# Loading the first head group of a causal attention chunk by chunk, behind the stores of its queries and keys

**Profile.** How to read it: one execution, slowest core, us unless ns; L and a number is a source line. 1 busy time by engine, 2 the same in 40 slices (tenths; PEclk the granted TensorE clock), 3 DMA queues, 4 the chain that set the end, 5 groups by cost and what they waited for, 6 DMA issues and landing times.

```text
span 831.3 us, 12185 instructions
## 1 busy us (share of the span) xinstructions
PE 717.1 (86%) x4454; PEld 353.2 (42%) x4454; DVE 601.5 (72%) x1377; ACT 435.9 (52%) x827; POOL 151.7 (18%) x204
## 2 busy tenths in 40 slices
PE   5639989999999999999999999599799999832990
PEld 3512322233334333343333333345567777721780
DVE  6639889988888999888996753648795676750333
ACT  2501446576776666666667777233355556301530
POOL 5700000100003111010110112201130003254442
PEclk9855699999999999999999999889899999955995
DMA  5669600000430002500000000500000000002105
GB/s 129 151 120 135 161 1 1 1 2 1 59 57 2 2 1 40 76 1 1 2 2 0 2 1 1 227 1 1 1 1 1 1 2 27 11 16 66 32 27 165
DMA packets 30223, 31.66 MB, mean 38 GB/s; under 512 B 3892, under 2 KB 26492, under 8 KB 29892
## 3 DMA queue, kind: packets, MB, share of 16 engines
q1 hardware_dynamic: 28372, 28.35, 15.9%
q0 software_dynamic: 1792, 2.54, 1.0%
HBM read 20.64 MB, written 11.12 MB: 38 GB/s over the span
## 4 chain that ended last, share of the span: by engine, by line
PE 69%; DVE 19%; DMA 4%; issue 3%; ACT 2%; SPq 2%; POOL 1%; POOLq 0%; DVEq 0%; ACTq 0%
PE ps L1235 66%; DVE tmax L904 8%; SPq L373 2%; DMA QS<-qk_parts_dram 2%; DVE stats L801 1%; DVE KS L1058 1%; POOL slot_in_dram L595 1%; DVE nrm L815 1%; DVE QS L922 1%; PE ps L1326 1%; DMA KS<-picked_dram 1%; ACT pT L672 1%; DVE mv L806 1%; PE ps L1595 1%; DVE pT L1006 0%
## 5 line engine op out<-in xcount | busy, mean ns | idle before, releaser
L904 DVE TENSOR_REDUCE tmax<-ps 128x1 f32<-128x512 f32 (+3 forms) x640 | 349.1, 603 | 69.7 <-PE ps L1235 67.3
L672 ACT ACTIVATE pT<-ps 128x512 f32<-128x512 f32 (+3 forms) x640 | 298.5, 537 | 187.0 <-PE ps L1235 184.6
L1235 PE MATMUL ps<-KS,QS 96*128 96x512 bf16 (+3 forms) x640 | 228.3, 370 | 27.6 <-DMA QS<-qk_parts_dram 18.2
L1235 PE MATMUL ps<-QS,KS 104*128 104x512 bf16 (+3 forms) x640 | 221.8, 354 | 3.3 <-ACT pT L672 1.6
L1235 PE MATMUL ps<-pT,Vg 128*32 128x512 f32 (+3 forms) x1280 | 151.3, 545 | 0.4 <-ACT pT L672 0.2
L1235 PEld LDWEIGHTS ps<-KS,QS 96*128 96x128 bf16 x640 | 63.5, 99 | 178.8 <-DVE tmax L904 132.2
L573 POOL TENSOR_SCALAR_AFFINE_SELECT pT<-pT 128x512 f32<-128x512 f32 x64 | 40.8, 637 | 418.5 <-ACT pT L672 418.5
L1235 PEld LDWEIGHTS ps<-QS,KS 104*128 104x128 bf16 x640 | 62.6, 99 | 72.1 <-ACT pT L672 32.0
L1235 PE MATMUL ps<-hT,pfold 128*128 128x512 f32 x128 | 60.1, 592 | 0.0
L743 ACT ACTIVATE KS<-ps 128x1024 f32<-128x1024 f32 x32 | 32.8, 1024 | 51.3 <-PE ps L1235 51.3
L1235 PE MATMUL ps<-causal,identb 128*128 128x128 bf16 x256 | 59.7, 234 | 0.0
(11 more groups left out here) (200 smaller groups left out, 671.8 us busy)
## 6 DMA issues: line engine op xcount, KB each, us to landing
QS<-in_L_ffn_w_dram SPq DMA_DIRECT2D x2, 2048.0 KB, 10.1
KS<-qk_parts_dram SPq DMA_DIRECT2D x9, 384.0 KB
qk_parts_dram<-shared SPq DMA_DIRECT2D x24, 128.0 KB, 2.5
picked_dram<-zeros SPq DMA_DIRECT2D x1, 2048.0 KB, 22.3
KS<-picked_dram SPq DMA_DIRECT2D x8, 256.0 KB, 4.7
QS<-qk_parts_dram SPq DMA_DIRECT2D x6, 256.0 KB
slot_in_dram<-zeros SPq DMA_DIRECT2D x1, 1320.0 KB, 17.1
QS<-qk_parts_dram SPq DMA_DIRECT2D x3, 384.0 KB
```

The costliest lines, as they stand in the source:

```text
L672: act.activation(pT[:, u % 3, j, off:CW], ps[:, n % 3, off:CW], ACT.Exp, scale=SCALE)\
L904: dve.tensor_reduce(tmax[:, it % 2, HG * qi + j, kc:kc + 1], ps[:, 3 + a % 3, 0:w], AX.X, ALU.max).then_inc(a_maxed, 1)
L1235: return pe.matmul(o, lhsT, rhs, start=start, stop=stop, skip_group_check=True)
```

**Timings so far.**

| | before |
|---|---|
| median of 3 runs | 831.98 us (830.75 to 833.19) |
| span of the profiled execution | 831.3 us |
| TensorE busy | 717.1 us (86%) |
| VectorE busy | 601.5 us (72%) |
| ScalarE busy | 435.9 us (52%) |
| GpSimd busy | 151.7 us (18%) |
| L1235, first score matmul: idle before it | 18.2 us, ended by the DMA `QS<-qk_parts_dram` |
| DMA queue of SyncE | 28.35 MB, 15.9% of 16 engines |

**Task.**

```python
def heads(W):
    return (x @ W).reshape(B, S, NUM_HEADS, D_K).transpose(0, 2, 1, 3)
Q, K, V = (heads(WQ), heads(WK), heads(WV))
score = jnp.einsum('bhqd,bhkd->bhqk', Q, K) / jnp.sqrt(jnp.asarray(D_K, x.dtype))
score = score + mask
score = score - jnp.max(score, axis=-1, keepdims=True)
score = jnp.exp(score)
score = score / jnp.sum(score, axis=-1, keepdims=True)
out = jnp.einsum('bhqk,bhkd->bhqd', score, V)
...
h = _layernorm(x, axis=-1) * (1 + ca) + sa
x = x + ga * _L0_attn_ref(h, L0_attn_WQ, L0_attn_WK, L0_attn_WV, L0_attn_WO)
h = _layernorm(x, axis=-1) * (1 + cb) + sb
x = x + gb * _L0_ffn_ref(h, ...)
... the second layer: block linear attention (8 heads, blocks of 32), then 8 experts with top 2 ...
```

**Patch.** Group 0 is loaded in three parts with a semaphore each: chunk 0 from SyncE's queue between the stores of chunks 1 and 2, chunk 1 from ScalarE's queue after its share of the projections, chunks 2 and 3 together after all stores have landed. `load_ones(0)` moves behind the stores of chunk 2. GpSimd writes the row of ones right after clearing `KS[:, 0]` and `QS[:, 0]` and signals `heads_free[0]` there; the patterns, the values' buffer and `hT`'s border columns come after and signal `pat_ready`. TensorE waits for each part before the first piece that reads it, and for the ones before the first unit.

```diff
--- before.py
+++ after.py
@@ -213,8 +213,9 @@
         qk_stored = [sem(f"qk_stored{i}") for i in range(2)]
         v_ready = sem("v_ready")
         heads_loaded = [sem(f"heads_loaded{i}") for i in range(2)]
-        last_chunk_loaded = sem("last_chunk_loaded")
+        first_loaded = [sem(f"first_loaded{i}") for i in range(3)]
         vg_ready = sem("vg_ready")
+        pat_ready = sem("pat_ready")
 
         heads_free = [sem(f"heads_free{i}") for i in range(2)]
         a_ready = sem("a_ready")
@@ -315,9 +316,18 @@
         assert sorted(pairs) == [(k, q) for k in range(3) for q in range(3)] and DK * len(pairs) <= ROWS
         LOADS = sum(len(runs) for runs in RUNS)
 
+        def head_loads(b, first, lo, hi):
+
+            for k, dst in ((1, KS), (0, QS)):
+                at = 0
+                for a, n in RUNS[1 - k]:
+                    yield (dst[at:at + DK * n, b, :, lo:hi],
+                           qk_dram[k, first:first + HG, a:a + n, :, lo:hi].rearrange("j a d s -> (a d) j s"))
+                    at += DK * n
+
         def heads_there(g):
 
-            return 16 * (HG + LOADS * (g // 2 + 1))
+            return 16 * (HG + LOADS * ((g + 1) // 2))
 
 
 
@@ -407,29 +417,26 @@
 
             def load_heads(b, first, lo, hi, s):
 
-                for k, dst in ((1, KS), (0, QS)):
-                    at = 0
-                    for a, n in RUNS[1 - k]:
-                        src = qk_dram[k, first:first + HG, a:a + n, :, lo:hi].rearrange("j a d s -> (a d) j s")
-                        load(dst[at:at + DK * n, b, :, lo:hi], src, s)
-                        at += DK * n
+                for dst, src in head_loads(b, first, lo, hi):
+                    load(dst, src, s)
 
             def load_ones(b):
 
-                sp.wait_ge(heads_free[b], 1)
                 for j in range(HG):
                     load(KS[ROWS + 2 * j:ROWS + 2 * j + 2, b, j, :], onerow[:, :], heads_loaded[b])
 
-            for t in range(CH - 1):
-                store_parts(t)
+            store_parts(0)
+            store_parts(1)
+            sp.wait_ge(heads_free[0], 1)
+            sp.wait_ge(qk_stored[0], 16 * 6)
+            load_heads(0, 0, 0, CW, first_loaded[0])
+            store_parts(2)
             load_ones(0)
-
-            sp.wait_ge(qk_stored[0], 16 * 6 * 2)
-            sp.wait_ge(qk_stored[1], 16 * 6)
-            load_heads(0, 0, 0, CW * (CH - 1), heads_loaded[0])
-            store_parts(CH - 1)
-            sp.wait_ge(qk_stored[1], 16 * 6 * 2)
-            load_heads(0, 0, CW * (CH - 1), S, last_chunk_loaded)
+            store_parts(3)
+            for stored in qk_stored:
+                sp.wait_ge(stored, 16 * 6 * 2)
+            load_heads(0, 0, 2 * CW, S, first_loaded[2])
+            sp.wait_ge(heads_free[1], 1)
             load_ones(1)
             load_heads(1, HG, 0, S, heads_loaded[1])
 
@@ -511,26 +518,29 @@
             def clear(t, b):
                 link(pool.memset(t[:, b, :, :].rearrange("p h s -> p (h s)").bitcast(F32), 0.0))
 
+            def clear_values(b):
+                link(pool.memset(Vg[:, b, :, :, :], 0.0))
+                return pool.memset(Vg[:, b, :, :, DK:DK + 1], 1.0)
+
             clear(KS, 0)
             rstd_of(0)
             rstd_of(1)
             clear(QS, 0)
             rstd_of(2)
-            rstd_of(3)
+            pool.memset(onerow[:, :], 1.0).then_inc(heads_free[0], 1)
+            pool.wait_ge(heads_free[0], 1)
             link(pool.memset(identb[:, :], 0.0))
             pattern(identb[:, :], 0, [[-1, P]], 1, ALU.not_equal, 1.0)
             link(pool.memset(causal[:, :], 0.0))
             pattern(causal[:, :], 0, [[-1, P]], 1, ALU.is_ge, MASKED)
-            link(pool.memset(onerow[:, :], 1.0))
-            for b in range(2):
-                if b == 1:
-                    clear(KS, b)
-                    clear(QS, b)
-                link(pool.memset(Vg[:, b, :, :, :], 0.0))
-                link(pool.memset(Vg[:, b, :, :, DK:DK + 1], 1.0))
-
-                pool.memset(hT[:, b, 0:S + 2:S + 1], 0.0).then_inc(heads_free[b], 1)
-                pool.wait_ge(heads_free[b], 1)
+            rstd_of(3)
+            link(clear_values(0))
+            pool.memset(hT[:, :, 0:S + 2:S + 1], 0.0).then_inc(pat_ready, 1)
+            pool.wait_ge(pat_ready, 1)
+            clear(KS, 1)
+            clear(QS, 1)
+            clear_values(1).then_inc(heads_free[1], 1)
+            pool.wait_ge(heads_free[1], 1)
 
             def copy_v(g):
 
@@ -661,6 +671,11 @@
                 act.activation(pfold[:, 4 * t:4 * t + 4, :], ps[:, 5, :].rearrange("p (h f) -> p h f", h=4),
                                ACT.Copy).then_inc(fold_ready, 1)
 
+
+            act.wait_ge(heads_free[0], 1)
+            act.wait_ge(qk_stored[1], 16 * 6)
+            for dst, src in head_loads(0, 0, CW, 2 * CW):
+                act.dma_start(dst, src).then_inc(first_loaded[1], 16)
 
             for u, (it, kb) in enumerate(units):
                 off = P * max(0, kb - CT * items[it][1])
@@ -1355,10 +1370,14 @@
                 if j == HG - 1:
                     ins.then_inc(pv_done, 1)
 
-            pe.wait_ge(heads_loaded[0], heads_there(0))
+            pe.wait_ge(v_ready, CH)
+            pe.wait_ge(qk_rest, 2 * CH)
+            pe.wait_ge(pat_ready, 1)
+            pe.wait_ge(first_loaded[0], 16 * LOADS)
             for a in range(piece_end[0]):
                 score_piece(a)
             turn_maxima(0)
+            pe.wait_ge(heads_loaded[0], heads_there(0))
             for u, (it, kb) in enumerate(units):
                 g, c = items[it]
                 if kb == 0:
@@ -1376,8 +1395,8 @@
                         if a in piece_end[CH - 1::CH]:
                             new = items[pieces[a][0]][0]
                             pe.wait_ge(heads_loaded[new % 2], heads_there(new))
-                        if a == piece_end[CH - 2]:
-                            pe.wait_ge(last_chunk_loaded, 16 * LOADS)
+                        if a in piece_end[0:2]:
+                            pe.wait_ge(first_loaded[1 + piece_end.index(a)], 16 * LOADS)
                         score_piece(a)
                 for what, n in turns[u]:
                     if what == 'maxima':
```

**Effect.** Faster: a run takes 1.7% less time than it did.

The changed kernel took 817.80 us (median of 4 runs, 817.12 to 818.53) against 831.85 us (median of 4 runs, 830.75 to 833.19): 14.05 us less, ratio 0.9829 with the 95% interval 0.9815 to 0.9843. The profiled execution after took 817.23 us by its own time and has a span of 815.5 us.

A forecast was written before the change was run, and what follows sets the result against it. The prediction took TensorE's 18.22 us wait for the first head group's loads as the bound. From 832.0 us it took 14.1 for the earlier start, giving 817.9, and 0.9 for the clock: 817.0 us, range 811.5 to 822.0.

The forecast's parts named there:

- the start from 54.1 to 40.0 us: TensorE's first score piece, released by VectorE's last fold instead of the first group's loads: 14.1 us earlier.
- chunk 0 would be there by about 37 us: Group 0's first loads: eight loads, 576 KB, at about 0.37 us of queue time each, landing before the start.
- VectorE's folds, due to end at 39.97 us: Before the first score: TensorE waits for all VectorE folds, the last ending at 39.97 us, so scores start near 40.0.
- Chunk 0's issue near 29 us: SyncE's queue: chunk 0's eight loads can be issued near 29 us, between the stores of chunks 1 and 2.
- GpSimd's new order costs nothing on the path: GpSimd's reordered clears and row of ones before the start: claimed no cost on the path.
- Neither chunk 1 nor chunks 2 and 3 would be waited for: Group 0's later loads: chunk 1 there near 49.8 us; chunks 2 and 3, leaving near 50, needing 9, before about 67.
- The way to the slower side: Last loads share DMA engines until about 84 us, 17 us after needed, ending near 835 us; slower given 0.03.
- The clock: After TensorE's pause: a shorter pause may bring the fast clock back sooner, saving up to 4 us more, counted 0.9.
- VectorE's pace: Behind the clock step: VectorE retired 71 reductions in 40 us at clock 1.00, 32 in 20 us at 0.57.

**Why the prediction was right.**

**The main cause.** TensorE no longer waits for the load of three chunks that could leave only after the stores of the third. Chunk 0's loads leave behind the stores of the second chunk, at 31.0 us instead of 36.7, and carry a third of the bytes; the first score piece starts at 40.55 us instead of 54.12, and the 13.57 us arrive at the end, of 14.05 us between the medians. That this start is the cause, and not the new order of loads in itself, is shown by the changed kernel with TensorE held until all three parts are there: it started at 59.34 us and took 835.89 us, 18.1 us more for a start 18.8 us later.

**The sum.** The prediction took the start from 54.1 to 40.0 us, 14.1 us, and 0.9 us more for the clock, and came to 817.0 us. Measured were 817.80 us, with 13.6 us of start and nothing that the runs give to the clock. The start came 0.5 us too late and the 0.9 us were not there; that the forecast is off by only 0.8 us is in part luck, as it set out from 832.0 us, where 17 later runs of the kernel before have 831.35.

**What sets the new start.** It said that chunk 0 would be there by about 37 us and that VectorE's folds, due to end at 39.97 us, would release TensorE instead. The wait is indeed ended by the last fold, which ended at 40.49 us. With four folds moved away, the first piece again followed a fold, at 40.08 us, so the load was there by then; whether it was there at 37 us no run shows.

**Chunk 0's issue near 29 us**, between the stores of the second and the third chunk, was a miss of 2 us without effect: the stores of the second chunk kept SyncE's queue until 30.9 us, and the loads left at 31.0.

**GpSimd's new order costs nothing on the path**, said the prediction, and this was a small miss. Going back to its old order (with chunk 1 loaded from SyncE's queue) let the first piece start 0.8 us earlier, at 39.77 us. The prediction let the start pass at 40.0 us; it was 40.55 us. At the end this hardly counts: that kernel took 817.48 us.

**Neither chunk 1 nor chunks 2 and 3 would be waited for**, and this was right. For chunks 2 and 3 two misses cancelled. They were to leave near 50 us and need some 9 us, so be there near 59. They left at 46.35 us, and where a kernel waited for them they landed 12.6 us after the first of them had left, at 59.3 us. They are first read at 67.3 us, so there was room for either. Chunk 1's first piece follows the exponentials' first matmul at 50.3 us, with no wait for a DMA, whether it was loaded from ScalarE's queue or from SyncE's.

**The way to the slower side**, that the stores of the last chunk still land at 55 us and the last loads come too late behind them, did not come: those stores had landed when the loads left at 46.35 us.

**The clock.** The step that the shorter pause might bring the fast clock back sooner, worth up to 4 us and counted as 0.9, is not borne out. In the two profiles the clock did come back 20 us earlier, at 77.4 instead of 97.4 us, and gave 1.75 us. But with TensorE held until all parts were there it stood still for 21.8 us, longer than the 18.2 us of the kernel before, and the clock was back 37.7 us after the first score piece and the rest of the kernel took 775.3 us, much as in the changed kernel (36.9 and 775.0 us). And with most of the pause of the kernel before filled by matmuls the time stayed at 831.17 us against 831.35; there the clock fell in the 3.25 us that were left, and was at 0.50 again in the dense work that followed. In five executions in which TensorE stood for 2.9 to 21.8 us before the first piece, the clock was back 36.9 to 38.3 us after it, and the rest of the kernel took 775.0 to 775.6 us. Only the profiled execution of the kernel before had it back after 43.2 us and a rest of 777.2 us. Beside that step the prediction set VectorE's pace, 71 reductions in 40 us at a granted clock of 1.00 against 32 in 20 us at 0.57, and misread the row: these are its instructions of all kinds, and the maxima over score pieces among them are 61 and 28. The Trainium skill, in TensorE: Matmul & The Clock Gate, section "What's actually happening", says that the array's clock has two states, 1.2 and 2.4 GHz, and that activity decides between them; the windows agree on the two states (0.50 and 1.00), but a TensorE that was busy for 25.97 of 27 us stayed at the lower one, so here the rows decide.

**What to carry to other kernels.**

When a buffer is written and read back in pieces, let the first reader wait for the first piece alone, and put its loads in the queue right behind the stores that they need; with no second queue and no earlier clears that took the kernel from 831.35 to 817.48 us. Before pricing such a wait, look in program order for what else the waiting engine needs: the gain ends there, here at VectorE's folds, 3.4 us after TensorE ran dry. And where one pair of profiles differs by more than the medians do, compare the time from a common event to the end across several executions before giving the difference to the change.

**What the runs showed of the hardware.**

**A clear on GpSimd beside VectorE's normalisation.** Timeline of the kernel after:

```profile
22.71 1.81 POOL L522 MEMSET Vg<- 128x2048 f32 x1
...
23.00 2.17 DVE L830 TENSOR_SCALAR nrm<-X,mv,rstd 128x128 f32<-128x128 f32 x4
```

VectorE's four subtract-and-scale instructions took 2.17 us while GpSimd cleared `Vg`. The first of the four took 1.60 us and ended at 24.60 us, just behind the clear, which ended at 24.52. The same four took 1.11 us in the kernel before (at 23.49 us), where GpSimd's long clears lay elsewhere, and the four for another chunk 1.10 us (at 18.15 us) with GpSimd idle. That delays VectorE's part of chunk 1: its stores kept SyncE until 30.9 us instead of 29.8 with GpSimd's old order, and ScalarE, which needs them landed before it may overwrite the parts, waited 3.6 us instead of 2.2. The folds, and with them the start, come later for it. The Trainium skill, in SBUF — State Buffer, section "Who interferes with whom", says that `tensor_scalar` can run in a mode that takes the port pair which VectorE shares with GpSimd, and that the one that issues first then holds the pair for its whole instruction while the other stands. The trace agrees: the clear started first, at 22.71 us, and VectorE's first instruction ended only after it. The delay was seen beside the clear and gone with the old order; the port itself no row shows.

**A low clock under full load.** In all six traces TensorE ran at 0.50 for 27 us or more once the dense score work had begun, and then at 1.00, whether it had stood for 2.9 or for 21.8 us before the first score piece. In the 2 us ahead of that work it was nearly idle in every trace (busy for 0.39 to 0.59 us). What starts and what ends that stretch no run here was made to find.
